# Epsilon as a group of statistics, half of a centring behind the power, half of the output centred by ScalarE

**Profiler page.** The page is one execution under the profiler, slowest core; times in us unless marked ns, Lnnn a source line. Parts: engine busy times, 40 slices in busy tenths (PEclk is TensorE's granted clock), DMA queues, the critical chain, the costliest instruction groups (busy, mean ns, idle before and its releaser), DMA issues.

```text
span 155.9 us, 2651 instructions; the slowest of 8 cores (154.8 to 155.9 us)
## 1 busy us (share of the span) xinstructions
PE 148.7 (95%) x914; PEld 131.5 (84%) x914; DVE 131.7 (85%) x312; ACT 110.2 (71%) x210; POOL 6.8 (4%) x17
## 2 busy tenths in 40 slices
PE   6989999999999999999999999999999999999970
PEld 6888999899989888888888888888788888888870
DVE  1857368867699999999999998888998899999864
ACT  3156577778599998979798894763865798777600
POOL 1300000000000000000000000011250000000001
PEclk9999999999999999999999999999999999999996
DMA  6799999999997599999872817433486899960002
GB/s 147 166 385 311 332 336 330 338 330 345 341 343 267 166 259 275 311 338 334 328 287 35 306 66 273 135 116 153 137 287 184 308 297 280 296 238 0 2 0 67
DMA packets 6636, 36.83 MB, mean 236 GB/s; under 512 B 864, under 2 KB 1248, under 8 KB 3040
## 3 DMA queue, kind: packets, MB, share of 16 engines
q1 hardware_dynamic: 6480, 36.54, 71.8%
q10 hardware_dynamic: 144, 0.13, 0.2%
HBM read 36.41 MB, written 0.26 MB: 235 GB/s over the span
## 4 chain that ended last, share of the span: by engine, by line
PE 87%; DMA 6%; DVE 3%; SPq 1%; issue 0%; ACT 0%; DVEq 0%
PE psX L395 7%; DMA raw<-w_lat 6%; PE psS L359 5%; PE psS L356 5%; PE psS L355 5%; PE psW L359 5%; PE psW L355 5%; PE psW L356 5%; PE psS L482 4%; PE psQ L359 4%; PE psQ L356 4%; PE psQ L355 4%; PE psS L481 2%; PE psQ L395 2%; PE psO L517 2%; PE psO L513 2%
## 5 line engine op out<-in xcount | busy, mean ns | idle before, releaser
L667 DVE TENSOR_TENSOR cut_lo<-raw,cut_hi 128x1024 fp32r<-128x1024 f32 (+2 forms) x64 | 72.2, 1154 | 4.8 <-ACT cut_hi L902 4.4
L902 ACT ACTIVATE cut_hi<-raw 128x1024 fp32r<-128x1024 f32 (+2 forms) x64 | 61.2, 1000 | 4.9 <-PE psW L359 3.2
L969 ACT ACTIVATE probs<-probs,nmax 128x128 f32<-128x128 f32 (+1 forms) x32 | 14.1, 446 | 0.6 <-DVE nmax L733 0.6
L355 PE MATMUL psS<-cut_hi,xT_hi 128*128 128x512 f32 x36 | 14.3, 398 | 0.0
L356 PE MATMUL psS<-cut_lo,xT_hi 128*128 128x512 f32 x36 | 14.2, 396 | 0.0
L359 PE MATMUL psS<-cut_hi,xT_lo 128*128 128x512 f32 x36 | 14.2, 396 | 0.0
L355 PE MATMUL psW<-cut_hi,o_hi 128*128 128x512 f32 x32 | 13.2, 412 | 0.0
L356 PE MATMUL psW<-cut_lo,o_hi 128*128 128x512 f32 x32 | 12.6, 395 | 0.0
L371 PE MATMUL psX<-ident 128*128 128x128 f32 x66 | 10.3, 327 | 1.5 <-POOL ident L316 1.5
L371 PEld LDWEIGHTS psX<-ident 128*128 128x128 f32 x66 | 9.9, 239 | 1.6 <-POOL ident L316 1.5
L395 PE MATMUL psX<-xT_own,raw 128*128 128x128 f32 x96 | 11.2, 275 | 0.0
(11 more groups left out here) (191 smaller groups left out, 339.1 us busy)
## 6 DMA issues: line engine op xcount, KB each, us to landing
raw<-w_gu SPq DMA_DIRECT2D x10, 1024.0 KB, 7.2
raw<-w_q SPq DMA_DIRECT2D x8, 1024.0 KB, 14.6
raw<-w_o SPq DMA_DIRECT2D x8, 1024.0 KB, 12.1
raw<-w_dn SPq DMA_DIRECT2D x10, 512.0 KB, 5.1
raw<-w_lat SPq DMA_DIRECT2D x2, 512.0 KB, 8.8
raw<-w_k SPq DMA_DIRECT2D x1, 1024.0 KB, 14.1
raw<-w_v SPq DMA_DIRECT2D x1, 1024.0 KB, 17.8
x_own<-x SPq DMA_DIRECT2D x1, 256.0 KB, 3.2
```

The source lines that it names most:

```text
L355: nc.tensor.matmul(dst, hi_l, hi_r, start=start and n == 0, stop=False)
L667: nc.vector.tensor_tensor(cut_piece(cut_lo, piece), raw_piece(piece), fp(cut_piece(cut_hi, piece)), ALU.subtract).then_inc(cut_done, 1)
L902: return nc.scalar.activation(dst, src, ACT.Copy)
L969: nc.scalar.activation(p, p, ACT.Exp, bias=nmax[:, i:i + 1], accum_out=rsum[:, i:i + 1]).then_inc(exp_done, 1)
```

**Timings so far.**

- median of 3 runs: 157.45 us (157.24 to 157.53)
- profiled execution: span of the slowest core (core 4): 155.9 us
- spans of the other cores: 154.8 to 155.3 us
- granted TensorE clock, mean of each core: 0.992 to 1.000
- busy share: TensorE / VectorE / ScalarE / GpSimd: 95% / 85% / 71% / 4%
- chain that ended last: TensorE / DMA / VectorE: 87% / 6% / 3% of the span

**Computes.**

```python
def _layernorm(x, axis=-1, eps=1e-05):
    m = jnp.mean(x, axis=axis, keepdims=True)
    v = jnp.var(x, axis=axis, keepdims=True)
    return (x - m) / jnp.sqrt(v + eps)
...
    x = L0_attn_hidden_states                                   # (4, 256, 512) float32
    x = x + _layernorm(_L0_attn_ref(_layernorm(x), ...))        # 32 heads of 128, 8 key heads through latents
    x = x + _layernorm(_L0_ffn_ref(_layernorm(x), ...))         # shared expert, and 2 of 16 routed experts
    return x
```

**Modification.** Three things are changed. The statistics' tile gets one more group for each norm, written once at the start, zero but for one entry of 512 times epsilon, and bn_aggr reads it along with the measured groups (12 columns for X0, X1, A and R, 18 for Y), so that the variance contains epsilon; the add of epsilon on VectorE and its tile are gone, and the power reads the variance itself. In norm A the centring is done in two halves, the second behind the second piece of x1. In norm Y, ScalarE computes mean minus y for the right half of the columns, from PSUM, and VectorE's last operation subtracts the scaled result from x1.

```diff
@@ -158,9 +158,8 @@
         x_own = sb("x_own", [P, HID])
         xT_hi, xT_lo = cut_pair("xT", [P, CH, S])
         xT_own = sb("xT_own", [P, CH, OWN])
-        bn = sb("bn", [P, 5, 12])
+        bn = sb("bn", [P, 5, 18])
         mean_var = sb("mean_var", [P, 5, 2])
-        veps = sb("veps", [P, 5])
         rstd = sb("rstd", [P, 5])
         q_sb = sb("q_sb", [P, HPG * D])
         q_turned = sb("q_turned", [P, 2, HPG, BLOCK])
@@ -209,7 +208,8 @@
         out_stored = sem("out_stored")
         const_step, consts_ready = sem("const_step"), sem("consts_ready")
         hi_done, cut_done = sem("hi_done"), sem("cut_done")
-        stat_step, veps_done, rstd_done = sem("stat_step"), sem("veps_done"), sem("rstd_done")
+        stat_step, moments_done, rstd_done = sem("stat_step"), sem("moments_done"), sem("rstd_done")
+        eps_placed = sem("eps_placed")
         normed = sem("normed")
         turn_mm, xT_hi_done, xT_lo_done = sem("turn_mm"), sem("xT_hi_done"), sem("xT_lo_done")
         xT_own_done = sem("xT_own_done")
@@ -231,7 +231,7 @@
         gu_mm, silu_done, hid_done = sem("gu_mm"), sem("silu_done"), sem("hid_done")
         hT_mm, hid_hi_done, hid_lo_done = sem("hT_mm"), sem("hid_hi_done"), sem("hid_lo_done")
         d_mm, y_half = sem("d_mm"), sem("y_half")
-        y_centred, y_added = sem("y_centred"), sem("y_added")
+        y_centred, y_negated, y_added = sem("y_centred"), sem("y_negated"), sem("y_added")
 
 
         def landed(c, q):
@@ -273,7 +273,7 @@
 
         X0, X1, A, R, Y = range(5)
 
-        STAT_STEPS = 2
+        EPS_AT = [6, 6, 6, 6, 12]
 
         block = top.enter_context(nc.Block())
 
@@ -318,8 +318,8 @@
 
             def deviation(row):
 
-                pool.wait_ge(veps_done, row + 1)
-                nc.gpsimd.tensor_tensor(rstd[:, row:row + 1], veps[:, row:row + 1], neg_half[:],
+                pool.wait_ge(moments_done, row + 1)
+                nc.gpsimd.tensor_tensor(rstd[:, row:row + 1], mean_var[:, row, 1:2], neg_half[:],
                                         ALU.pow).then_inc(rstd_done, 1)
 
             for row in (X0, X1, A, R):
@@ -669,15 +669,14 @@
 
             def stats(row, src):
                 nc.vector.bn_stats(bn[:, row, 0:6], src).then_inc(stat_step, 1)
-                moments(row, bn[:, row, 0:6])
-
-            def moments(row, parts):
-                n_stat[0] += STAT_STEPS
-                dve.wait_ge(stat_step, n_stat[0] - 1)
-                nc.vector.bn_aggr(mean_var[:, row, :], parts).then_inc(stat_step, 1)
+                moments(row)
+
+            def moments(row):
+
+                n_stat[0] += 1
                 dve.wait_ge(stat_step, n_stat[0])
-                nc.vector.tensor_scalar(veps[:, row:row + 1], mean_var[:, row, 1:2], EPS, None,
-                                        ALU.add).then_inc(veps_done, 1)
+                nc.vector.bn_aggr(mean_var[:, row, :], bn[:, row, 0:EPS_AT[row] + 6]).then_inc(moments_done, 1)
+                dve.wait_ge(moments_done, row + 1)
 
             def normalise(dst, src, row, parts):
 
@@ -744,9 +743,16 @@
                 low(pT_hi_done, g + 1, pT_lo[:], psT[:].rearrange("p a b -> p (a b)")[:, 0:6 * P], pT_hi[:], pT_lo_done)
 
 
+            nc.vector.memset(bn[:], 0.0).then_inc(stat_step, 1)
+            dve.wait_ge(stat_step, 1)
+            n_stat[0] += 1
+            for row in (X0, X1, A, R, Y):
+                at = EPS_AT[row] + 2
+                nc.vector.memset(bn[:, row, at:at + 1], HID * EPS).then_inc(eps_placed, 1)
             for e in range(NE):
                 nc.vector.memset(number[:, e:e + 1], float(e)).then_inc(router_step, 1)
 
+            dve.wait_ge(eps_placed, 5)
             dve.wait_ge(x_landed[0], 16)
             stats(X0, x_in[0][:])
             dve.wait_ge(x_landed[1], 16)
@@ -800,11 +806,19 @@
 
             dve.wait_ge(w_mm, NG)
             stats(A, psW[:])
-            nc.vector.tensor_scalar(y_mid[:], psW[:], mean_var[:, A, 0:1], None, ALU.subtract).then_inc(a_centred, 1)
+            def centre(half):
+                at = slice(half * HID // 2, (half + 1) * HID // 2)
+                nc.vector.tensor_scalar(y_mid[:, at], psW[:, at], mean_var[:, A, 0:1], None,
+                                        ALU.subtract).then_inc(a_centred, 1)
+
+            centre(0)
             dve.wait_ge(x_centred, 1)
             dve.wait_ge(a_centred, 1)
             dve.wait_ge(rstd_done, A + 1)
-            for cs in X1_PARTS:
+            for part, cs in enumerate(X1_PARTS):
+                if part == 2:
+                    centre(1)
+                    dve.wait_ge(a_centred, 2)
                 at = slice(cs.start * P, cs.stop * P)
                 nc.vector.scalar_tensor_tensor(out=x1[:, at], in0=y_mid[:, at], scalar=rstd[:, A:A + 1],
                                                in1=x_in[0][:, at], op0=ALU.mult, op1=ALU.add).then_inc(x1_added, 1)
@@ -881,18 +895,19 @@
             nc.vector.bn_stats(bn[:, Y, 0:6], bank_y[0])
             dve.wait_ge(d_mm, PAIRS)
             nc.vector.bn_stats(bn[:, Y, 6:12], bank_y[1]).then_inc(stat_step, 1)
-            moments(Y, bn[:, Y, :])
-            for half in range(2):
-                at = slice(half * HID // 2, (half + 1) * HID // 2)
-                nc.vector.tensor_scalar(y_mid[:, at], bank_y[half], mean_var[:, Y, 0:1], None,
-                                        ALU.subtract).then_inc(y_centred, 1)
+            moments(Y)
+            nc.vector.tensor_scalar(y_mid[:, 0:HID // 2], bank_y[0], mean_var[:, Y, 0:1], None,
+                                    ALU.subtract).then_inc(y_centred, 1)
             dve.wait_ge(x1_shifted, 1)
             dve.wait_ge(rstd_done, Y + 1)
-            for half in range(2):
-                at = slice(half * HID // 2, (half + 1) * HID // 2)
-                dve.wait_ge(y_centred, half + 1)
-                nc.vector.scalar_tensor_tensor(out=y_out[:, at], in0=y_mid[:, at], scalar=rstd[:, Y:Y + 1], in1=x1[:, at],
-                                               op0=ALU.mult, op1=ALU.add).then_inc(y_added, 1)
+            dve.wait_ge(y_centred, 1)
+            nc.vector.scalar_tensor_tensor(out=y_out[:, 0:HID // 2], in0=y_mid[:, 0:HID // 2], scalar=rstd[:, Y:Y + 1],
+                                           in1=x1[:, 0:HID // 2], op0=ALU.mult, op1=ALU.add).then_inc(y_added, 1)
+
+            dve.wait_ge(y_negated, 1)
+            nc.vector.scalar_tensor_tensor(out=y_out[:, HID // 2:], in0=y_mid[:, HID // 2:], scalar=rstd[:, Y:Y + 1],
+                                           in1=x1[:, HID // 2:], op0=ALU.mult, op1=ALU.subtract,
+                                           reverse1=True).then_inc(y_added, 1)
 
         @block.scalar
         def _(act):
@@ -1074,6 +1089,10 @@
                 hidden_high(u)
                 cut(todo - ahead)
 
+            act.wait_ge(moments_done, Y + 1)
+            nc.scalar.activation(y_mid[:, HID // 2:], bank_y[1], ACT.Identity, bias=mean_var[:, Y, 0:1],
+                                 scale=-1.0).then_inc(y_negated, 1)
+
             act.wait_ge(y_added, 2)
             act.dma_start(out[:, HID // 2:], y_out[:, HID // 2:]).then_inc(out_stored, 16)
```

**Forecast.** The prediction took TensorE to bound the kernel from the first gate-up to the last down matmul. Middle norm +0.31 us and last norm -0.15 us summed to +0.16 us, giving 157.6 us, range 157.1 to 158.0.

**After the run.** New time over old: 1.0036, so close to no change.

The changed kernel took 157.87 us (median of 7 runs, 157.64 to 158.31), the kernel before, measured beside it, 157.39 us (7 runs, 157.10 to 157.60): a ratio of 1.0036, 95% interval 1.0023 to 1.0049. The change costs about 0.57 us by the ratio (0.48 by the medians).

What follows compares the result with a forecast made beforehand.

Steps and rivals of the forecast that it cites:

- the norm in the middle is paid in full: Middle norm: TensorE is busy in all of 45.40 us afterwards, so any delay to the transposes of x1 reaches the end.
- The power in the middle 0.15 us earlier: Middle norm: without the epsilon add, power and first x1 piece come about 0.15 us earlier, at 104.37 instead of 104.52.
- The third piece held up by the second half of the centring: Middle norm: third x1 piece waits for the second half of the centring, ending at 105.85 against 105.53, 0.31 us later.
- The last norm 0.15 us shorter: Last norm: epsilon add goes, ScalarE does the second centring in the power's shadow; gain 0.15 us from the earlier power.
- The first norms bring nothing: First norms: they get earlier, but the first weights' arrival starts the matmuls there, so the gain is 0.
- only the vector chains in front of that stretch and behind it can move the time: First gate-up to last down matmul: TensorE busy in all of 45.40 us, so only vector chains around it change the time.
- the forecast of +0.16 us: Whole kernel: +0.31 in the middle norm less 0.15 in the last, 157.6 us, no change by 0.2%; same 0.48.
- a table load: Last norm, slower side: ScalarE's new function needs one, second output piece some 0.5 us late, about 158.3; slower 0.35.

**Why the prediction was right in part and missed the size.**

The measured outcome, 0.36% slower, has two causes of about equal size and one gain. Halving the centring of the middle norm puts the last piece of x1 behind it and costs 0.36 us net; the larger statistics' tile and the tile taken out moved every later tile by 96 bytes, and at the new addresses the feed-forward stretch took 0.39 us longer, 0.36 of it in its 120 down matmuls, 3 ns each on average; the shorter chain of the last norm gives back 0.16 us. The sum is +0.59 us against 0.57 measured. The sizes are those of one profiled execution of each kernel, mean of its eight cores.

- That the norm in the middle is paid in full because TensorE never waits after it: right. TensorE was busy without a gap from the first gate-up to the last down matmul, in all of 45.40 us before and of 45.75 us after.
- The power in the middle 0.15 us earlier: right. From the aggregation's start to the first piece of x1 it was 1.14 us before and 0.99 us after. The aggregation grew from 0.18 to 0.21 us, as estimated.
- The third piece held up by the second half of the centring, 0.31 us net: right in the mechanism, 0.05 us too small. Of that, 0.03 us is the third piece itself, reckoned at 0.45 us and measured at 0.48. From norm A's bn_stats to the last transposes it was 2.94 us before and 3.30 us after. With the centring put back whole (and the tiles 32 bytes further on) it was 2.90 us, so the halving itself costs 0.40 us, and without it 0.04 us of the earlier power would have been left, as the whole centring then ends later than the power.
- The last norm 0.15 us shorter: right, 0.16 us (2.01 us to 1.85 us from the last aggregation to the end of the output). ScalarE's half needed no table load and ran beside the power. The Trainium skill, "ScalarE: Activation LUTs", section "Table sets: the hidden batching unit", says that cheap functions such as copy and identity are in every table set; this trace agrees for the set that ScalarE had loaded: it had two table loads before and two after on each core, the last of them some 43 us ahead of ScalarE's half.
- The first norms bring nothing: as forecast, as far as the traces tell. The first latent matmul started at 10.42 us on the mean before and at 10.37 us after, and single cores differ by over a microsecond.
- The step that failed is the first one, that "only the vector chains in front of that stretch and behind it can move the time": it took the feed-forward stretch itself as fixed, since its instructions are the same. It went from 46.08 to 46.47 us. With an unused tile of 96 bytes alone put into the kernel before, it took 46.47 us too; with 32 bytes of padding in the changed kernel it took 46.18 us. As a whole, the kernel with the unused tile took 157.98 us beside 157.58 (ratio 1.0009, interval 0.9976 to 1.0042), which alone would settle nothing. This missing term of 0.39 us is why the forecast of +0.16 us, counted as no change, became a measured slowdown of 0.57 us. That the 157.87 us lie within 157.1 to 158.0 is luck as far as this term goes: the range was drawn for other causes, a table load and the third piece, and was wide enough for this one.

The same change with the padding of 32 bytes and the centring whole took 157.37 us beside 157.58 us of the kernel before (0.9977, interval 0.9946 to 1.0008): not shown to be faster. And 0.4 us of what its stretches are shorter is in the attention stage, which fell as much in the kernel before with 128 unused bytes in front of the moved tiles, so it isn't a gain of the change.

**What to carry to other kernels.**

Splitting an operation to start a consumer earlier pays only if the consumer needs the first part first; where it takes the last part before it goes on, the split delays it by the piece that was put in between. Where tiles are laid one behind the other, a change of a tile's size or the removal of one moves everything behind it, so when two kernels with the same matmuls differ in a stretch where TensorE never waits, compare the start-to-start times of the matmuls and try the old kernel with padding alone before the code is blamed. Where a few tenths of a microsecond matter, keep the addresses fixed while comparing, or put tiles that grow behind the operands of the matmuls.

**What the runs showed of the hardware.**

The pace of TensorE's matmuls here changed with the byte address of the tiles in SBUF that hold their stationary operand, all of them at multiples of 32. The feed-forward stretch took 46.08, 46.29, 46.47 and 46.20 us with all tiles behind the statistics' tile moved by 0, 64, 96 and 128 bytes, the cores of one kernel within 0.14 us, at a granted clock of 1.00, that is 2.4 GHz. With only the two tiles of hidden values that the down matmuls load moved, by 32 bytes, it took 46.36 us. The 120 down matmuls, 256 columns wide, took 14.63 us at 0 bytes and 14.98 at 96, summed from start to start; the 120 gate-up matmuls, 512 columns wide and with a stationary operand that had not moved, 28.25 and 28.29 us. The attention stage took 91.4 to 91.5 us at 0, 64 and 96 bytes and 91.0 to 91.1 us at 128 bytes, with the old code and the new; there the 96 matmuls of the output projection, 512 columns wide, went from 22.92 to 22.65 us. The Trainium skill, "SBUF — State Buffer", section "Operand start alignment", states that a float32 operand must start at a multiple of 4 bytes, as a matter of legality and not of speed; all addresses here meet that, and the stretches differ by up to 0.39 us all the same. What the address does inside the chip, whether it acts on TensorE's reads or through ScalarE and VectorE, which write the same tiles, and the rule by which one place is better than another, these runs don't show.
